# Softmax reciprocals spread over the partitions by two DMAs, with a new order of the steps

### Which function is being tuned?

```python
# layer 0: Chebyshev polynomials of the scaled adjacency (4 orders), then
def _att_layer(h, mask, wv, bv, wk, bk, wq, bq):
    v = jnp.tanh(h @ wv + bv)
    q = jnp.tanh(h @ wq + bq)
    k = jnp.tanh(h @ wk + bk)
    scores = jnp.einsum('bnd,bmd->bnm', q, k)
    att = jax.nn.softmax(scores * mask - NEG * (1.0 - mask), axis=2)
    return jnp.einsum('bnm,bmd->bnd', att, v)
h1 = jnp.tanh(x @ enc_w + enc_b)
h2 = _att_layer(h1, mask, a1_wv, ...)
h3 = _att_layer(h2, mask, a2_wv, ...)
z = relu(relu(concat([h2, h3]) @ m_w1 + m_b1) @ m_w2 + m_b2) @ m_w3 + m_b3
# then a graph convolution (gcn) and a last propagation with adj
```

### What was edited?

`spread_inv` on PE and `copy_inv` on ACT are gone. After the reciprocal, the DMA queue of SP writes `inv_total` (128x4, 2 KB) to a tensor in DRAM, waits until it has landed, and reads it back onto all 128 partitions of `inv_row` (2 KB each). Since DRAM then holds it in the order (partition, block), DVE's multiplication reads `inv_row` with a stride of four elements. Besides, the lists of all four engines have a new order: `encode` on ACT and `norm_enc` on POOL stand in the list of the next round, `values.1` on PE comes later, after `mlp2`, and `attend.2` stands right behind `keys.1`. The table `FIRST`, with the steps of age 0 for the first round, is changed to fit and is left out of the diff below.

```diff
--- before.py
+++ after.py
@@ -36,46 +36,42 @@
 
 ORDER = {
     "tensor": """
-        queries.1-1 turn_a0-0 turn2.2-2 turn3.2-2 keys.1-1 turn_a1-0 spread_inv.2-2 values.1-1
-        turn_a2-0 turn_a3-0 attend.2-2 scores0.1-1 cheb_ht-0 scores1.1-1 scores2.1-1 mlp1-2
-        turn0.1-1 cheb_weights-0 scores3.1-1 turn1.1-1 mlp2-2 turn2.1-1 cheb_prop3-0 turn3.1-1
-        mlp3-2 cheb_fold3-0 spread_inv.1-1 attend.1-1 cheb_prop2-0 queries.2-1 cheb_fold2-0
-        gcn_prop-2 keys.2-1 gcn_fold-2 cheb_prop1-0 scores0.2-1 cheb_fold1-0 values.2-1 scores1.2-1
-        scores2.2-1 turn0.2-1 last_prop-2 enc_ht-0 scores3.2-1 turn1.2-1 encode-0 last_fold-2""".split(),
+        turn1.2-2 turn2.2-2 queries.1-1 turn_a0-0 turn3.2-2 turn_a1-0 keys.1-1 attend.2-2
+        turn_a2-0 turn_a3-0 scores0.1-1 scores1.1-1 cheb_ht-0 mlp1-2 scores2.1-1 cheb_weights-0
+        turn0.1-1 scores3.1-1 turn1.1-1 mlp2-2 values.1-1 cheb_prop3-0 turn2.1-1 turn3.1-1
+        mlp3-2 cheb_fold3-0 attend.1-1 cheb_prop2-0 queries.2-1 gcn_prop-2 cheb_fold2-0 keys.2-1
+        gcn_fold-2 cheb_prop1-0 scores0.2-1 cheb_fold1-0 values.2-1 scores1.2-1 scores2.2-1
+        turn0.2-1 last_prop-2 enc_ht-0 scores3.2-1 last_fold-2 encode-0""".split(),
     "scalar": """
-        exp3.2-2 queries.1-1 copy_pt2.2-2 copy_pt3.2-2 copy_at0-0 keys.1-1 row_sum0-0 copy_at1-0
-        row_sum1-0 values.1-1 copy_at2-0 row_sum2-0 copy_at3-0 copy_inv.2-2 row_sum3-0 cheb_ht-0
-        exp0.1-1 exp1.1-1 copy_pt0.1-1 mlp1-2 exp2.1-1 copy_pt1.1-1 mlp2-2 exp3.1-1 copy_pt2.1-1
-        cheb_copy3-0 copy_pt3.1-1 copy_inv.1-1 cheb_copy2-0 queries.2-1 gcn_copy-2 keys.2-1
-        cheb_copy1-0 values.2-1 exp0.2-1 exp1.2-1 copy_pt0.2-1 enc_ht-0 last_copy-2 exp2.2-1
-        encode-0 copy_pt1.2-1""".split(),
+        exp2.2-2 values.2-2 copy_pt0.2-2 encode-1 exp3.2-2 copy_pt1.2-2 queries.1-1 copy_pt2.2-2
+        copy_pt3.2-2 copy_at0-0 copy_at1-0 keys.1-1 row_sum0-0 copy_at2-0 copy_at3-0 row_sum1-0
+        row_sum2-0 cheb_ht-0 exp0.1-1 row_sum3-0 mlp1-2 exp1.1-1 copy_pt0.1-1 copy_pt1.1-1
+        exp2.1-1 exp3.1-1 mlp2-2 values.1-1 cheb_copy3-0 copy_pt2.1-1 copy_pt3.1-1 cheb_copy2-0
+        queries.2-1 gcn_copy-2 keys.2-1 cheb_copy1-0 exp0.2-1 exp1.2-1 last_copy-2 enc_ht-0""".split(),
     "vector": """
-        stats_cheb-0  invert.2-2  norm_cheb-0 split_at0-0 split_at1-0
-        split_at2-0 split_at3-0 attend.2-2 mask0.1-1 mask1.1-1 cheb_ht-0 mask2.1-1 
-        cheb_weights-0 mask3.1-1  invert.1-1  mlp3-2
-        cheb_fold3-0 stats_gcn-2 attend.1-1 norm_gcn-2 cheb_fold2-0 gcn_fold-2 stats_last-2
-        mask0.2-1 cheb_fold1-0 stats_enc-0 norm_last-2 mask1.2-1 norm_enc-0 mask2.2-1 enc_ht-0  mask3.2-1  last_fold-2""".split(),
+        invert.2-2 stats_cheb-0 split_at0-0 norm_cheb-0 split_at1-0 attend.2-2 split_at2-0
+        split_at3-0 mask0.1-1 cheb_ht-0 mask1.1-1 mask2.1-1 cheb_weights-0 mask3.1-1 invert.1-1
+        mlp3-2 stats_gcn-2 cheb_fold3-0 norm_gcn-2 attend.1-1 cheb_fold2-0 gcn_fold-2
+        stats_last-2 mask0.2-1 cheb_fold1-0 stats_enc-0 norm_last-2 mask1.2-1 norm_enc-0
+        mask2.2-1 enc_ht-0 mask3.2-1 last_fold-2""".split(),
     "gpsimd": """
-        norm_cheb-0 add_cheb_bias-0 split_qk.1-1 mask_bias-1 roots-0 cheb_u3-0 more_roots-0
-        norm_gcn-2 split_qk.2-1 cheb_f0-0 norm_last-2 norm_enc-0
-        add_mlp_bias-0""".split(),
+        norm_enc-1 norm_cheb-0 split_qk.1-1 mask_bias-1 add_cheb_bias-0 roots-0 cheb_u3-0
+        more_roots-0 norm_gcn-2 split_qk.2-1 cheb_f0-0 add_mlp_bias-1 norm_last-2""".split(),
...
@@ -213,6 +209,7 @@
         inv_total = sb("inv_total", [P, RB])
         pt = sb("pt", [P, RB, N])
         inv_row = sb("inv_row", [P, N])
+        inv_d = nc.dram_tensor("inv_d", [P, RB], F32)
         z1_t = sb("z1_t", [P, N])
         z2_t = sb("z2_t", [P, N])
         x2 = sb("x2", [P, RB, C])
@@ -254,7 +251,8 @@
         v_ready = sem("v_ready")
         scores_ready = sem("scores_ready")
         pt_ready = sem("pt_ready")
-        inv_ready = sem("inv_ready")
+        inv_sent = sem("inv_sent")
+        inv_spread = sem("inv_spread")
         pv_ready = sem("pv_ready")
         mlp_ready = sem("mlp_ready")
         gcn_ready = sem("gcn_ready")
@@ -268,7 +266,6 @@
         qkv_done = sem("qkv_done")
         probs_done = sem("probs_done")
         pt_copied = sem("pt_copied")
-        inv_copied = sem("inv_copied")
         z_done = sem("z_done")
 
         var_ready = {t: sem(f"var_ready_{t}") for t in ("pre", "post")}
@@ -403,6 +400,20 @@
                 sp.dma_start(x_in[g.slot][:], x_d[g.n]).then_inc(x_loaded[g.slot], 16)
                 sp.dma_start(a_nat[g.slot][:], adj_d[g.n]).then_inc(a_loaded[g.slot], 16)
 
+            def spread(g, a):
+
+                sp.wait_ge(inv_done, 2 * g.n + a + 1)
+                if follows(g, a):
+
+                    sp.wait_ge(inv_spread, 16 * (2 * g.n + a))
+                sp.dma_start(inv_d[:], inv_total[:]).then_inc(inv_sent, 16)
+                sp.wait_ge(inv_sent, 16 * (2 * g.n + a + 1))
+                if follows(g, a):
+
+                    sp.wait_ge(attended, 2 * g.n + a)
+                sp.dma_start(inv_row[:], inv_d.rearrange("p i -> (p i)").partition_broadcast(P))\
+                    .then_inc(inv_spread, 16)
+
             def store(g):
                 sp.wait_ge(out_done, g.n + 1)
                 sp.dma_start(out_d[g.n], x_out[g.slot][:]).then_inc(x_out_free[g.slot], 16)
@@ -416,12 +427,17 @@
                 sp.dma_start(to, what).then_inc(weights_in, 16)
             load(Graph(0, 1), False)
             load(Graph(0, 2), False)
-            load(Graph(0, 3))
-            store(Graph(0, 0))
-            for n in range(1, B):
+            spread(Graph(0, 0), 0)
+            for n in range(B):
+                if n:
+                    store(Graph(0, n - 1))
+                spread(Graph(0, n), 1)
                 if n + SLOTS < B:
+                    sp.wait_ge(inv_spread, 16 * (2 * n + 2))
                     load(Graph(0, n + SLOTS))
-                store(Graph(0, n))
+                if n + 1 < B:
+                    spread(Graph(0, n + 1), 0)
+            store(Graph(0, B - 1))
             for s in range(SLOTS):
                 sp.wait_ge(x_out_free[s], 1 + 16 * len(range(s, B, SLOTS)))
 
@@ -648,10 +664,6 @@
                         .then_inc(pt_copied, 1)
                 return f
 
-            def copy_inv(g, a):
-                act.wait_ge(inv_ready, 2 * g.n + a + 1)
-                sc.activation(inv_row[:], turn_ps[1][:], ACT.Copy).then_inc(inv_copied, 1)
-
             def mlp(k, to, ps, bias):
                 def f(g):
                     act.wait_ge(mlp_ready, 3 * g.n + k + 1)
@@ -671,11 +683,11 @@
                 **layer(0, queries=queries, keys=keys, values=values, exp0=exponent(0),
                     exp1=exponent(1), copy_pt0=copy_pt(0), exp2=exponent(2),
                     copy_pt1=copy_pt(1), exp3=exponent(3), copy_pt2=copy_pt(2),
-                    copy_pt3=copy_pt(3), copy_inv=copy_inv),
+                    copy_pt3=copy_pt(3)),
                 **layer(1, queries=queries, keys=keys, values=values),
                 **layer(1, exp0=exponent(0), exp1=exponent(1), copy_pt0=copy_pt(0),
                     exp2=exponent(2), copy_pt1=copy_pt(1), exp3=exponent(3),
-                    copy_pt2=copy_pt(2), copy_pt3=copy_pt(3), copy_inv=copy_inv),
+                    copy_pt2=copy_pt(2), copy_pt3=copy_pt(3)),
                 "mlp1": mlp(0, z1_t, post_ps, b1_s), "mlp2": mlp(1, z2_t, post_ps, b2_s),
                 "gcn_copy": copy_y("post", 0, 2, post_ps[:]),
                 "last_copy": copy_y("post", 1, 2, post_ps[:]),
@@ -863,13 +875,19 @@
 
             def invert(g, a):
                 dve.wait_ge(probs_done, 8 * g.n + 4 * a + 4)
+                if follows(g, a):
+
+                    dve.wait_ge(inv_sent, 16 * (2 * g.n + a))
                 ve.reciprocal(inv_total[:], total[:]).then_inc(inv_done, 1)
 
             def attend(g, a):
                 to = h3_t if a else h2_t[g.slot]
                 dve.wait_ge(pv_ready, 2 * g.n + a + 1)
-                dve.wait_ge(inv_copied, 2 * g.n + a + 1)
-                ve.tensor_tensor(to[:], turn_ps[0][:], inv_row[:], ALU.mult).then_inc(attended, 1)
+                dve.wait_ge(inv_spread, 16 * (2 * g.n + a + 1))
+                ve.tensor_tensor(to[:].rearrange("h (i p) -> h i p", p=P),
+                                 turn_ps[0][:].rearrange("h (i p) -> h i p", p=P),
+                                 inv_row[:].rearrange("h (p i) -> h i p", i=RB),
+                                 ALU.mult).then_inc(attended, 1)
 
             def mlp3(g):
                 dve.wait_ge(mlp_ready, 3 * g.n + 3)
@@ -1139,15 +1157,6 @@
                                       probs[:, i, j * P:(j + 1) * P], ident[:])
                 mm.then_inc(pt_ready, 1)
 
-            def spread_inv(g, a):
-
-                pe.wait_ge(inv_done, 2 * g.n + a + 1)
-                pe.wait_ge(pt_copied, 8 * g.n + 4 * a + 4)
```

(21 more changed lines are left out.)

### Where does the old version spend its time?

The page is one execution under the profiler, slowest core; times in us unless marked ns, Lnnn a source line. Parts: engine busy times, 40 slices in busy tenths (PEclk is TensorE's granted clock), DMA queues, the critical chain, the costliest instruction groups (busy, mean ns, idle before and its releaser), DMA issues.

```text
span 849.8 us, 11643 instructions
## 1 busy us (share of the span) xinstructions
PE 768.0 (90%) x3846; PEld 538.0 (63%) x3880; DVE 560.4 (66%) x1631; ACT 445.5 (52%) x929; POOL 363.6 (43%) x492
## 2 busy tenths in 40 slices
PE   7787999989999998999999898999989899998865
PEld 4455666766766676766667576676767667665533
DVE  4656677676767767676776768676676867675432
ACT  3164727474563747466473746547374645726330
POOL 4343545253444526354453525345461634542200
PEclk9999999999999999999999999999999999999995
DMA  6000102020010202010020202002020200000000
GB/s 189 28 2 6 51 1 63 1 62 1 13 51 1 62 1 62 0 39 25 1 63 1 62 1 63 1 1 63 1 62 1 63 1 6 2 0 7 1 6 6
DMA packets 29323, 22.77 MB, mean 27 GB/s; under 512 B 19536, under 2 KB 21072, under 8 KB 29264
## 3 DMA queue, kind: packets, MB, share of 16 engines
q1 hardware_dynamic: 28272, 21.80, 8.9%
q10 hardware_dynamic: 992, 0.23, 0.1%
HBM read 19.93 MB, written 2.10 MB: 26 GB/s over the span
## 4 chain that ended last, share of the span: by engine, by line
PE 53%; POOL 15%; issue 15%; DVE 12%; ACT 5%; POOLq 0%; ACTq 0%; DVEq 0%
PE turn_ps L1155 13%; PE pre_ps L1021 8%; PE post_ps L1021 4%; PE pre_ps L1038 4%; POOL rstd_pre L448 3%; PE turn_ps L1138 3%; POOL k_lo L525 2%; PE pre_ps L980 2%; DVE h_nat_pre L760 2%; POOL centred_pre L451 2%; PE qkv_ps L1089 2%; DVE score_ps L853 2%; PE qkv_ps L1094 2%; PE post_ps L1170 2%; DVE h_nat_pre L752 2%
## 5 line engine op out<-in xcount | busy, mean ns | idle before, releaser
L639 ACT ACTIVATE negz<-negz,negmax 128x512 f32<-128x512 f32 x128 | 92.2, 721 | 64.3 <-DVE negmax L861 64.2
L448 POOL TENSOR_TENSOR rstd_post<-vareps_post,nhalf 128x4 f32<-128x4 f32 x32 | 32.8, 1024 | 203.1 <-DVE vareps_post L742 203.1
L1155 PE MATMUL turn_ps<-pt,v_n 128*128 128x512 f32 x256 | 115.2, 592 | 0.0
L853 DVE TENSOR_TENSOR score_ps<-score_ps,a_nat 128x512 f32<-128x512 f32 x128 | 89.1, 696 | 17.6 <-PE score_ps L1124 16.7
L861 DVE CUSTOM_DVE_ANT_0 negz<-score_ps,gate 128x512 f32<-128x512 f32 x128 | 88.6, 692 | 4.4
L598 ACT ACTIVATE y_t_pre<-pre_ps 128x512 f32<-128x512 f32 x48 | 28.7, 597 | 115.0 <-PE pre_ps L1021 115.0
L1021 PE MATMUL pre_ps<-at_hi,u_pair_pre 128*128 128x512 f32 x192 | 84.8, 441 | 2.9 <-DVE u_pair_pre L780 2.6
L646 ACT ACTIVATE pt<-turn_ps 128x512 f32<-128x512 f32 x128 | 74.0, 592 | 17.9 <-PE turn_ps L1138 15.8
L448 POOL TENSOR_TENSOR rstd_pre<-vareps_pre,nhalf 128x4 f32<-128x4 f32 x32 | 33.9, 1060 | 113.5 <-DVE vareps_pre L742 113.5
L1138 PEld LDWEIGHTS turn_ps<-ident,negz 128*128 128x128 f32 x512 | 60.7, 140 | 32.5 <-issue 15.9
L1138 PE MATMUL turn_ps<-ident,negz 128*128 128x128 f32 x512 | 75.4, 275 | 1.9 <-ACT negz L639 1.7
(11 more groups left out here) (157 smaller groups left out, 1764.0 us busy)
## 6 DMA issues: line engine op xcount, KB each, us to landing
a_nat<-in_adj SPq DMA_DIRECT2D x15, 1024.0 KB, 6.1
x_in<-in_x SPq DMA_DIRECT2D x16, 128.0 KB, 2.8
out<-x_out SPq DMA_DIRECT2D x16, 128.0 KB, 1.9
a_nat<-in_adj SPq DMA_DIRECT2D x4, 256.0 KB, 4.8
cheb_ws<-in_L_gnn_weight ACTq DMA_DIRECT2D x2, 64.0 KB, 3.3
att_w<-in_L_gnn_a_wv SPq DMA_DIRECT2D x2, 64.0 KB, 3.8
att_w<-in_L_gnn_a_wk SPq DMA_DIRECT2D x2, 64.0 KB, 3.6
att_w<-in_L_gnn_a_wq SPq DMA_DIRECT2D x2, 64.0 KB, 3.3
```

Source lines behind the costliest of these rows:

```text
L448: gp.tensor_tensor(rstd[t][:], vareps[t][:], nhalf[:, 0:RB], ALU.pow)\
L639: sc.activation(probs[:, i, :], negz[:, i, :], ACT.Exp, bias=negmax[:, i:i + 1], scale=-1.0, accum_out=total[:, i:i + 1]).then_inc(probs_d ...
L853: ve.tensor_tensor(score_ps[i % 2][:], score_ps[i % 2][:], a_nat[s][:, i, :], ALU.mult)\
L1155: mm = te.matmul(turn_ps[0][:], v_n[a][:, j * P:(j + 1) * P], pt[:, j, :], start=(j == 0), stop=(j == RB - 1))
```

### How fast was the old version?

| what | value |
|---|---|
| time, median of 3 runs | 851.47 us (851.32 to 852.67) |
| profiled execution: its time | 851.93 us |
| profiled execution: its span | 849.8 us |
| busy PE, DVE, ACT, POOL | 90%, 66%, 52%, 43% of the span |
| chain that ended last | PE 53%, POOL 15%, issue 15%, DVE 12%, ACT 5% |
| rounds of equal length in the trace | from 85 us to 771 us |
| granted TensorE clock | 1.00 in each round of 49 us up to 771 us |
| PE waited in all for `u_pair_post` (DVE), `k_t` (ACT), `negmax` (DVE) | 21.5, 14.1, 7.3 us |

### What was expected?

PE with its few waits was taken as the bound; 0.9 us (transposes) plus 0.85 us (`k_t` wait) made 1.75 us a round, counted as 1.5 us for new waits, over about 15 rounds 23 us: 828 us, range 813 to 845 us.

### Faster or slower?

Change in run time: -4.2%.

The changed kernel takes 816.66 us (815.54 to 816.84) against 852.07 us for the kernel before, measured beside it: ratio 0.9584, 95% interval 0.9571 to 0.9597. That is 35.4 us less.

The account below looks back on a forecast made before the run.

Parts of the forecast that it names:

- PE with its few waits sets the pace: Steady round of 49.00 us: PE is busy for 46.24 us, with no other engine near (DVE 34.66 us, ACT 27.70 us).
- Taking the transposes out gives PE 0.9 us a round: Two `spread_inv` of four transposes each leave PE's round, the next matmuls starting 0.44 us behind each: 0.9 us back.
- The wait for `k_t` goes: PE's 0.85 us a round before `values.1` should go, with `attend.2` (3.60 us) behind `keys.1` and `values.1` far later.
- Of the other waits I expect little: PE's other waits in a round, out of 2.76 us of waits in all, were expected to give little.
- `encode` on ACT makes a new wait before the queries: `encode`, behind an exponent, the values and a copy, comes close before `queries.1`; new waits cut 1.75 to 1.5 us.
- The two DMAs take about 5 us and just hide: From reciprocal to `inv_row` about 5 us, within 6.7 us to the end of `attend`; last rounds may cost 1-2 us.

### Why was the prediction right, and where its sum was wrong?

The main cause of the 35.4 us is the new order of the steps, not the DMAs. The order alone, with the transposes on PE and the copies on ACT as before, took 817.98 us against 851.71 us (33.7 us less); the DMAs alone, in the old order, took 855.14 us (3.4 us more); both together took 816.66 us. The order gains by laying long blocks of PE into PE's waits: of five waits in a round of the kernel before (0.8 us for `k_t`, 0.8 us for `u_pair_post`, 0.4 us for `negmax`, 0.3 us each for `at_lo` and `h_t`) only the one for `u_pair_post` is left, at 1.1 us with the order alone and 1.2 us in the changed kernel. Two of its moves put into the kernel before, `attend.2` of 3.5 us ahead of the values and `mlp1` of 1.7 us ahead of the third block of scores, took 833.57 us against 852.79 us, 19.2 us and more than half of the order's gain. That the rest comes the same way is argued from the waits that are gone, and not shown by a run.

Point by point:

- *PE with its few waits sets the pace.* Right. In all kernels DVE was busy 35.4 us a round or less, and the length of a round followed PE's work and waits.
- *Taking the transposes out gives PE 0.9 us a round.* Mis-sized. In the old order it gave 0.12 us a round (48.88 against 49.00 us). The transposes of layer 2 stood right ahead of PE's wait for `k_t`, and that wait grew by 0.43 us, nearly all that they had taken; of what those of layer 1 gave, 0.30 us were lost because DVE's multiplication, now longer, held up the masks and so `negmax`. In the new order, where the wait for `k_t` is gone, it gave 0.44 us (46.45 against 46.89 us), and 0.81 us when the multiplication was as short as before. So the 0.9 us hold only where no wait stands behind the step, and the forecast asked for neither that wait nor the longer multiplication.
- *A term was missing: the stride.* Reading the reciprocals with a stride of four elements makes DVE's multiplication 1.06 us in place of 0.69 us, and in layer 1 the next queries on PE wait for its end. With the stride taken out (which puts the reciprocals on the wrong nodes) the kernel took 810.50 us, 6.2 us less, and a round was 0.37 us shorter. So the change gave back nearly half of the 0.81 us that taking out the transposes was worth. The Trainium skill, on the page "SBUF — State Buffer" under "Door 1: The DMA port swizzle", says that accesses which step to a new line of 16 bytes each time pay a penalty; a stride of four float32 is 16 bytes, and the trace agrees with 0.37 us over 512 elements.
- *The wait for `k_t` goes.* Right: it is gone, with the values now some 12 us behind the keys on PE. With the values back behind the keys and all else as in the changed kernel, PE waited 1.98 us for `k_t` and the kernel took 862.08 us.
- *Of the other waits I expect little.* This is the step that failed: the order also took out those for `negmax`, `at_lo` and `h_t`. The forecast counted about 0.6 us a round for the order, 0.85 us less new waits; it gave 49.00 - 46.89 = 2.11 us. About 1.5 us of this are waits; 0.56 us stand as less busy time of PE at the same work, and their cause stays open. So does how much of the waits went because DVE's results came sooner: with the order alone DVE was busy 32.57 us a round in place of 34.66 us, at the same steps. Outside the thirteen steady rounds the order gave a few us more: in its trace, which is 34.9 us shorter than the one before, the steady rounds begin 2.1 us earlier (108.91 against 111.02 us), and what follows them takes 96.5 us in place of 101.8 us.
- *`encode` on ACT makes a new wait before the queries.* It did not: PE waited for it once in the whole changed run, for 0.9 us.
- *The two DMAs take about 5 us and just hide.* Right in size (1.6 and 4.1 us) and right for the rounds but one: there DVE waited 1.8 us for the second DMA, and the round was about 0.6 us longer. At the end, where the last graph runs alone, PE waited 2.6 and 2.4 us for the multiplications in place of 0.8 us each, so 3.4 us and not one or two.

That the time came out inside the range is in part luck, since two errors partly cancelled: the removed work was worth about 1.3 us in all (816.66 against 817.98 us, with intervals that overlap; 7.5 us with the stride taken out, 810.50 us) and not 13, and the order 33.7 us and not 10. An attribution of a time to a change of two halves needs both halves run.

### What carries over to other kernels?

Where one engine is busy for 94% of a round and walks a fixed list, list its waits in one round and look for a long block that doesn't depend on them; but move a block with a look at what it delays on the other engines, for the wait it fills may come back at the next step, and two moves together can be worth far more than either. Work taken off the busiest engine pays only as far as no wait stands right behind it; and what replaces it is to be priced where its result is consumed, here a multiplication that got 0.37 us longer in front of the next matmul. Latency that hides in the steady rounds shows in the last ones, where nothing else is left to do.

### What did the runs show of the hardware?

A wait of PE can cost more than its length. In the kernel with the values put back, PE was busy 1.02 of 3.00 us around the wait of 1.98 us. The windows view there and right behind it:

```profile
434.00:437.00 3.00, 1.02 (x3) 0.19 (x3) 1.80 (x4) 3.00 (x7) 2.25 (x4) 1.00 0.01 4
...
437.00:438.00 1.00, 1.00 (x10) 0.97 (x10) 0.31 (x1) 0.39 (x2) 1.00 (x1) 0.97 0.60 184
438.00:439.00 1.00, 1.00 (x4) 0.48 (x3) 0.00 (x0) 0.60 (x1) 0.92 (x2) 0.50 0.32 74
...
441.00:442.00 1.00, 1.00 (x3) 0.38 (x2) 0.00 (x0) 0.00 (x0) 0.00 (x0) 0.82 0.58 136
```

The granted clock (the column before the last two) falls to 0.50, that is from 2.4 to 1.2 GHz, right behind the wait, and is 1.00 again from 442 us on (0.82 from 441 to 442 us is a mean of both levels). PE is busy all the time from 437 us on, and the block of `attend` there takes 5.29 us in place of 3.70 us; the round is 50.40 us long. In the next round the same wait, 2.0 us, left the clock at 1.00, and the round took 48.75 us. The clock dipped in seven places between 100 and 760 us. The Trainium skill's page "TensorE: Matmul & The Clock Gate", Part 1, gives these two levels, the lower one for an idle engine and the upper one for a busy engine. The trace agrees with 0.50 behind the wait; that the same wait brought it in one round and not in the next, no row here explains. In the steady rounds of the kernel before and of the changed one, with no wait above 1.2 us, it stayed at 1.00; ahead of them it fell in the changed kernel too, to 0.50 from 70 to 72 us and from 80 to 82 us.
